# Row maxima of both key parities with one vector operation, masks dealt out by slot, filler rows by one indirect DMA

### What does this kernel compute?

```python
def attn(target):                          # (16, 256, 128)
    q, k, v = split(target @ w_qkv)        # 16 heads of 8
    scores = einsum('bhqd,bhkd->bhqk', q, k) / sqrt(8)
    scores = scores * causal - (1 - causal) * 1e10
    out = softmax(scores) @ v
    return layernorm(out @ w_proj + b_proj + target) * gamma + beta

def ffn(x):                                # rows on their own
    top2_p, top2_i = top_k(softmax(x @ gate_w.T), 2)
    w = top2_p / sum(top2_p)
    y_e = gelu(x @ w1[e] + b1[e]) @ w2[e] + b2[e]      # e in 0..13
    return clip(x + w[0] * y_e[top2_i[0]] + w[1] * y_e[top2_i[1]], -100, 100)

x = layernorm(x + attn(x))
return layernorm(x + ffn(x))
```

### Which lines change?

M becomes one tile of two banks. A unit of maxima now fills both banks, with the matmuls of the two parities (array rows 0 to 63 and 64 to 127) in turns, and one DVE reduction reads all 1,024 columns; an item has 6 units instead of 12, and a fill waits for the reduction before it. Other operations of DVE, POOL and PE are put at other places between the units. The POOL masks head pairs 3 to 6, PE the rest. The filler rows are written by one indirect DMA of 112 pieces of 16 rows, whose positions DVE computes from the counts, issued by POOL between the first and the second of the last item's four scatters.

```diff
-        for p in range(NP // 2):
-            for a in range(2):
-                M_UNITS.append((1, a, 2 * p, 2))
-            if p % 2:
-                for a in range(2):
-                    M_UNITS.append((0, a, 2 * p - 2, 4))
+        M_UNITS = [(1, 0, 2), (1, 2, 2), (0, 0, 4), (1, 4, 2), (1, 6, 2), (0, 4, 4)]
+        SELECTED = (3, 4, 5, 6)
...
         def maxima(t, r, i):
-                after(pe, m_reduced, NM * (t - 2) + i - 1)
-                rows = slice(TILE * a, TILE * a + TILE)
-                bank = M[a]
+                after(pe, m_reduced, NM * (t - 2) + i)
                 for j in range(ng):
-                    pe.matmul(bank[:, j * keys:j * keys + keys], q_stack[rows, b, g0 + j, half * P:half * P + P],
-                              k_stack[rows, b, g0 + j, 0:keys], start=(j == 0), stop=False, skip_group_check=True)
+                    for a in range(2):
+                        rows = slice(TILE * a, TILE * a + TILE)
+                        pe.matmul(M[a][:, j * keys:j * keys + keys], q_stack[rows, b, g0 + j, half * P:half * P + P],
+                                  k_stack[rows, b, g0 + j, 0:keys], start=(j == 0), stop=False, skip_group_check=True)
                 for c in range(2):
+                    for a in range(2):
...
         def reduce(i):
-                    dve.tensor_reduce(row_max[:, (r - 2) % R, a, g0:g0 + ng, half],
-                                      M[a][:, :].rearrange("p (h k) -> p h k", h=ng), X, ALU.max).then_inc(m_reduced, 1)
+                    dve.tensor_reduce(row_max[:, (r - 2) % R, :, g0:g0 + ng, half],
+                                      M_both[:, :].rearrange("p (a h k) -> p a h k", a=2, h=ng), X, ALU.max).then_inc(m_reduced, 1)
...
-        def pad_experts(eng, some):
-            for e in some:
-                at = eng.value_load(pad_row[0:1, e:e + 1], min_val=0, max_val=E * REGION - PADS * P)
-                eng.dma_start(sorted_rows[bass.ds(at, PADS * P)].rearrange("(p j) d -> p j d", j=PADS),
-                              pad[:, :, :]).then_inc(padded, 16)
...
+                        if t == B + 5 and n == 0:
+                            pool.wait_ge(pad_at_done, 1)
+                            pool.wait_ge(iotas, 6)
+                            pool.indirect_dma_start(sorted_rows, bass.IndirectOffsetOnAxis(ap=pad_at[0:E * PIECES, 0:1], axis=0),
+                                                    pad[0:E * PIECES].rearrange("p j d -> p (j d)"), None).then_inc(pieces_sent, 16)
...
+            pe.matmul(G[0:E * PIECES, E:E + 1], seen_wide[:, :, :].rearrange("p e j -> p (e j)"), ones_bf[:, 0:1], start=True, stop=True).then_inc(counts_ready, 1)
...
+            dve.tensor_tensor(pad_at[0:E * PIECES], G[0:E * PIECES, E:E + 1], piece_first[0:E * PIECES], ALU.add).then_inc(pad_at_done, 1)
```

More of the change, by code:

```diff
@@ L51, in transformer_layer @@
     TILES = -(-(2 * N // P + E - 1) // XR) * XR
-    PADS = 1
+    PIECES = 8
+    PIECE = P // PIECES
+    assert E * PIECES <= P
     HR = 3
@@ L123, in transformer_layer @@
         place = sb("place", [P, B, TT, 2], U32)
-        pad = sb("pad", [P, PADS, ROW])
+        piece_no = sb("piece_no", [P, 1], I32)
+        piece_skip = sb("piece_skip", [P, 1])
+        piece_first = sb("piece_first", [P, 1])
+        seen_wide = sb("seen_wide", [P, E, PIECES], BF16)
+        pad_at = sb("pad_at", [P, 1], U32)
         expert_unit = sb("expert_unit", [1, XR])
@@ L206, in transformer_layer @@
         wgt = sb("wgt", [P, NT, 2])
-        rows = sb("rows", [P, XR, ROW])
+        assert PIECE <= XR + YR
+        tile_rows = sb("tile_rows", [P, XR + YR, ROW])
+        rows = tile_rows[:, 0:XR]
+        y_rows = tile_rows[:, XR:XR + YR]
+        pad = tile_rows[:, 0:PIECE]
         rows_t = sb("rows_t", [P, HR, P])
@@ L225, in transformer_layer @@
         S = [ps(f"S{i}", [P, 1024]) for i in range(2)]
-        M = [ps(f"M{i}", [P, 512]) for i in range(2)]
+        M_both = ps("M", [P, 1024])
+        M = [M_both[:, 512 * i:512 * i + 512] for i in range(2)]
         O = ps("O", [P, 512])
@@ L309, in transformer_layer @@
         table = sem("table")
-        pad_rows_done = sem("pad_rows_done")
+        pieces_placed = sem("pieces_placed")
+        pad_at_done = sem("pad_at_done")
+        pieces_sent = sem("pieces_sent")
+        seen_widened = sem("seen_widened")
         tile_f_done = sem("tile_f_done")
@@ L369, in run_chunks @@
                 body(c, c % 2)
-        M_UNITS = []
-        for p in range(NP // 2):
-            for a in range(2):
-                M_UNITS.append((1, a, 2 * p, 2))
-            if p % 2:
-                for a in range(2):
-                    M_UNITS.append((0, a, 2 * p - 2, 4))
+        M_UNITS = [(1, 0, 2), (1, 2, 2), (0, 0, 4), (1, 4, 2), (1, 6, 2), (0, 4, 4)]
         NM = len(M_UNITS)
-        def m_units(u):
-            return range(max(0, 2 * u - 1), min(NM, 2 * u + 1))
+        assert NP == 8
+        SELECTED = (3, 4, 5, 6)
         def s_unit(t, u):
@@ L514, in _ @@
             run(sp, body)
-            sp.wait_ge(pad_rows_done, 1)
-            pad_experts(sp, range(ACT_PADS, E))
             sp.wait_ge(words_done, 2)
@@ L530, in load_rows @@
                             sp.wait_ge(scattered[i], 16 * 2 * TT * len(range(i, B, R)))
-                        sp.wait_ge(padded, 16 * (E + 1))
+                        sp.wait_ge(padded, 16)
+                        sp.wait_ge(pieces_sent, 16)
                     wait_apart(sp, rows_turned, s - XR + 1, ids_copied)
@@ L600, in more_constants, with clear_pad @@
                 pool.iota(tile_no_i[:, :], pattern=[[0, 1]], base=0, channel_multiplier=1).then_inc(iotas, 1)
-                pool.wait_ge(iotas, 4)
+                pool.wait_ge(iotas, 3)
                 pool.affine_select(out=earlier[:, :], in_=earlier[:, :], compare_op=ALU.is_gt, fill=0.0, base=0,
                                    pattern=[[1, P]], channel_multiplier=-1).then_inc(iotas, 1)
+            def clear_pad():
+                pool.memset(pad[:, :, :], 0.0).then_inc(iotas, 1)
+                pool.wait_ge(iotas, 5)
                 pool.memset(pad[:, :, D:ROW].bitcast(U32), 2 * N).then_inc(iotas, 1)
@@ L621, in body @@
                     s, n = s_unit(t, u)
-                    if on(s) and n % 2 == 0:
+                    if on(s) and n in SELECTED:
                         pool.wait_ge(exp_done, NP * s + n + 1)
@@ L629, in body @@
                         last.then_inc(masked, 1)
-                    if u == 4 and on(t - 4):
+                    if u == 6 and on(t - 4):
                         after(pool, ys_done, t - 4)
@@ L640, in body @@
                         pool.tensor_tensor(rstd[:, :], var_eps[:, :], minus_half[:, 0:TT], ALU.pow).then_inc(rstd_done, 1)
+                    for n in scatters(t, u) if on(t - 6) else ():
+                        q = (r - 6) % R
+                        if n == 0:
+                            pool.wait_ge(placed, t - 5)
+                            pool.wait_ge(x2_twice, t - 5)
+                            pool.wait_ge(row_ready, t - 5)
+                        pool.indirect_dma_start(sorted_rows, bass.IndirectOffsetOnAxis(
+                            ap=row_no[:, q * 2 * TT + n:q * 2 * TT + n + 1], axis=0), x2[:, q, n % 2, n // 2], None).then_inc(scattered[q], 16)
+                        if t == B + 5 and n == 0:
[3 more added lines that the diff above has]
+                                                    pad[0:E * PIECES].rearrange("p j d -> p (j d)"), None).then_inc(pieces_sent, 16)
                     if u == (0 if early(t) else 3) and on(t):
@@ L650, in body @@
                         more_constants()
-                    if u == 3 and on(t - 4):
+                    if u == 3 and t == 4:
+                        clear_pad()
+                    if u == 5 and on(t - 4):
                         if t == 4:
@@ L658, in body @@
                                            ALU.add).then_inc(residuals, 1)
[L659 to L667, removed]
             run(pool, body)
@@ L882, in keep_values, with place_pieces @@
                                 O[:, 0:T].rearrange("p (i h d) -> p i h d", i=TT, h=H)).then_inc(v_copied, 1)
+            def place_pieces():
+                dve.wait_ge(iotas, 3)
+                dve.tensor_copy(tile_no[:, :], tile_no_i[:, :]).then_inc(numbered, 1)
+                dve.tensor_scalar(piece_no[:, :], tile_no_i[:, :], PIECES.bit_length() - 1, None,
+                                  ALU.arith_shift_right).then_inc(pieces_placed, 1)
+                dve.wait_ge(pieces_placed, 1)
+                dve.tensor_scalar(piece_skip[:, :], piece_no[:, :], float(REGION - P), None, ALU.mult).then_inc(pieces_placed, 1)
+                dve.wait_ge(pieces_placed, 2)
+                dve.wait_ge(numbered, 3 + E + 2 + XR + 2)
+                dve.scalar_tensor_tensor(out=piece_first[:, :], in0=tile_no[:, :], scalar=float(PIECE), in1=piece_skip[:, :],
```

(66 more changed lines are left out.)

42 lines of the change are left out of this document (12 added, 30 removed).

### What does the profiler show before the change?

The page is one execution under the profiler, slowest core; times in us unless marked ns, Lnnn a source line. Parts: engine busy times, 40 slices in busy tenths (PEclk is TensorE's granted clock), DMA queues, the critical chain, the costliest instruction groups (busy, mean ns, idle before and its releaser), DMA issues. The chain is left out here.

```text
span 482.1 us, 12935 instructions
## 1 busy us (share of the span) xinstructions
PE 388.6 (81%) x4098; PEld 286.1 (59%) x4098; DVE 327.0 (68%) x1107; ACT 282.1 (59%) x672; POOL 298.7 (62%) x468
## 2 busy tenths in 40 slices
PE   3778999998999999999988986313999988995850
PEld 2445666765766676667655644203988877882840
DVE  7365688897788879878987745343677766660592
ACT  2105667765866686678656555203999887850064
POOL 6602345765866776687758486730677777775282
PEclk9999999998999999999999769555999999999795
DMA  3522276663323232323311010062333333321752
GB/s 102 149 58 65 72 212 157 156 139 99 99 75 91 78 93 77 92 75 86 79 37 36 7 36 23 33 103 51 95 98 103 101 91 98 104 60 32 245 160 88
DMA packets 74143, 44.08 MB, mean 91 GB/s; under 512 B 12849, under 2 KB 69955, under 8 KB 74076
## 3 DMA queue, kind: packets, MB, share of 16 engines
q1 hardware_dynamic: 65864, 33.17, 26.7%
q0 software_dynamic: 4544, 8.44, 5.3%
q10 hardware_dynamic: 3668, 1.66, 1.6%
HBM read 18.61 MB, written 12.43 MB: 64 GB/s over the span
## 5 line engine op out<-in xcount | busy, mean ns | idle before, releaser
L903 DVE TENSOR_REDUCE row_max<-M 128x2 f32<-128x512 f32 (+1 forms) x192 | 125.4, 674 | 25.0 <-PE M L1194 24.0
L711 ACT ACTIVATE probs<-S 128x768 f32<-128x768 f32 x128 | 101.9, 811 | 61.7 <-PE S L1163 39.7
L676 POOL DMA_INDIRECT results<-y_rows x78 | 79.0, 1013 | 41.6 <-DVE y_rows L1108 20.8
L1190 PE MATMUL M<-k_stack,q_stack 64*128 64x256 bf16 (+1 forms) x512 | 72.9, 261 | 14.1 <-DVE row_max L903 12.7
L666 POOL DMA_INDIRECT sorted_rows<-x,row_no x64 | 63.9, 998 | 18.0 <-issue 13.5
L627 POOL TENSOR_SCALAR_AFFINE_SELECT probs<-probs 128x256 f32<-128x256 f32 x128 | 50.1, 416 | 32.7 <-ACT probs L711 32.4
L1099 DVE COPY probs<-experts 128x642 f32 x78 | 47.7, 612 | 23.5 <-DVE y_rows L1108 21.7
L1213 PE MATMUL O<-probs,diag 128*32 128x256 f32 (+1 forms) x1024 | 58.6, 350 | 2.8 <-DVE row_chosen L949 2.8
L1194 PE MATMUL M<-ident_fold,mask_m 64*128 64x128 bf16 (+1 forms) x384 | 59.6, 249 | 0.0
L1376 PE MATMUL M<-probs,hT 128*128 128x128 f32 x312 | 51.9, 290 | 8.6 <-DVE y_rows L1108 6.7
L1190 PEld LDWEIGHTS M<-k_stack,q_stack 64*128 64x128 bf16 x512 | 32.3, 98 | 33.0 <-DVE row_max L903 28.8
(11 more groups left out here) (188 smaller groups left out, 706.8 us busy)
## 6 DMA issues: line engine op xcount, KB each, us to landing
q_stack<-diag SPq DMA_DIRECT2D x96, 64.0 KB
rows<-sorted_rows SPq DMA_DIRECT2D x78, 64.5 KB, 1.9
k_stack<-diag SPq DMA_DIRECT2D x78, 64.0 KB
xin<-in_L_attn_target_dram SPq DMA_DIRECT2D x16, 128.0 KB, 2.7
xres<-in_L_attn_target_dram SPq DMA_DIRECT2D x16, 128.0 KB, 2.6
q_stack<-results SPq DMA_DIRECT2D x8, 256.0 KB, 3.2
k_stack<-results SPq DMA_DIRECT2D x8, 256.0 KB, 3.6
out_dram<-probs SPq DMA_DIRECT2D x8, 256.0 KB, 2.3
```

The costliest lines, as they stand in the source:

```text
L676: pool.indirect_dma_start(results, bass.IndirectOffsetOnAxis(ap=y_rows[:, slot, D:ROW].bitcast(U32), axis=0), y_rows[:, slot, 0:D], None, ...
L711: act.activation(probs[:, n].rearrange("p (a q) -> p a q", a=2), S[n % 2][:, :].rearrange("p (a q) -> p a q", a=2)[:, :, 0:T + P], ACT.Exp ...
L903: dve.tensor_reduce(row_max[:, (r - 2) % R, a, g0:g0 + ng, half], M[a][:, :].rearrange("p (h k) -> p h k", h=ng), X, ALU.max).then_inc(m_r ...
L1190: pe.matmul(bank[:, j * keys:j * keys + keys], q_stack[rows, b, g0 + j, half * P:half * P + P], k_stack[rows, b, g0 + j, 0:keys], start=(j ...
```

### What were the times without the change?

| what | value |
|---|---|
| time, median of 3 | 483.81 us (483.76 to 486.06) |
| profiled execution, its own time | 483.85 us |
| its span in the profile | 482.1 us |
| PE, DVE, ACT, POOL busy | 388.6, 327.0, 282.1, 298.7 us |
| first and last start of a maximum reduction | 21.1 and 275.1 us |
| exponentials (8 a step) between 160 and 240 us | 40, so 16.0 us a step |
| PE queue waiting for the reductions, 160 to 240 us | 8.1 us before weight loads, 2.6 us before matmuls |
| one step: x2 transposed into M[0] from, last gate index found at | 207.78, 210.16 us |
| expert and block words written | 320.18 us |

### What happened to the run time?

Change in run time: -2.6%.

The changed kernel took 471.64 us, median of 10 runs (470.38 to 473.21), beside 484.66 us for the kernel before on the same chips; the ratio is 0.9735, with a 95% interval of 0.9707 to 0.9762. The execution that was profiled took 467.73 us, less than any of the ten, so the two spans (482.1 and 466.0 us) lie further apart than the medians.

A forecast was written before the change was run, and what follows sets the result against it. The prediction took PE to set the pace in attention before the change, and the chain of banks to limit the gain after it. 484 us less 10 in attention and 4 in the filler rows gave 470 us, range 458 to 482.

The forecast's parts named there:

- the filler rows: Between attention and experts: with one indirect DMA among the scatters, first load of rows at about 325.5, 4 us less.
- PE sets the pace: Mid-attention, kernel before: PE busy 38.7 of 40 us, DVE behind it at 34.5, a step taking 16.0 us.
- the turns of the parities: PE in attention: maxima matmuls in turns save about 25 us, their masks perhaps 15; 2.5 us of PE time a step.
- The chain through the banks: Attention step: six reductions, fills and handovers 11.4 us, with x2, gate and next fill 14.2; step near 15.2 expected.
- The stalls that were named as the way to a slower kernel: Attention: single M buffer makes PE and DVE wait for each other, step 0.9 us longer, 492 us; chance of slower 0.12.

### Why was the prediction right in its sum and wrong in its first step?

**The outcome.** 484 us became 471.6. Forecast were 470 us, as 10 us in attention and 4 us in the filler rows. Measured in the traces: attention ended 10.6 us earlier, the gap from its end to the first load of rows shrank from 17.4 to 12.9 us, and the expert stage took 1.0 us less. (The two profiled executions lie 16.1 us apart, the medians 13.0.)

**The main cause** is the shorter step of attention, 16.26 to 15.48 us, and what held it was VectorE's reductions and its fixed order, not PE. Over five even steps DVE's work fell by 0.27 us a step and its idle time by 0.51. The work: the reductions, 192 of 512 columns at 125.4 us in all, are 96 of 1,024 at 116.8, 0.54 us a step less; with two reductions a unit put back in the changed kernel the step was 15.75 us. The idle time: PE does the output projection ahead of the values now, and DVE no longer stands 0.84 us a step for it; but it stands 1.1 us for the gate logits where it had stood 0.4, so at the end of a step its waits fell only from 6.1 to 5.6 us in five steps. The longer wait has its place in the banks: before, x2 was turned into the first bank (at 207.78) while the second waited for its reduction (at 207.89); now the turning (at 204.56) begins after the last reduction has read both (203.03 to 204.26). The other idle time that went is before the reductions (3.7 to 2.3 us in five steps) and before the sums of the softmax (1.2 us to none). With the projection put back behind the values, and the gate logits ahead of the turned shifts, the changed kernel had a step of 16.13 us and took 476.5 us: then DVE has both waits.

The effects of undoing single parts (0.27 and 0.65 us, 0.15 for the dealing of the masks, 0.47 for the parities in turns) add up to 1.54 us, twice the gain of 0.78. They are not shares: each was measured in the changed kernel, and the gain also contains what the change costs, as the longer wait for the gate, 0.7 us a step. That this makes up the difference is argued, not shown.

**The step that failed: "PE sets the pace".** The prediction took this from PE's busy time, 38.7 of 40 us, and read the whole of attention's gain as PE work removed and partly given back. PE's busy time did fall, by 31.6 us and more than forecast in the maxima and their masks (132.5 to 72.0 us, where about 40 us less was forecast). But with the 384 mask matmuls of the maxima left out of the kernel before, PE had 1.2 us less to do a step and the kernel took 482.0 us against 482.6, a ratio of 0.9975 (0.9932 to 1.0018). With half of each reduction left out of the same kernel it took 468.3 us. So the reductions held the step and this part of PE's work did not. Halving took 3.2 us of reduction off a step, by 192 x (674 - 410 ns) / 16, and the step gave only 0.77 before something else held it; PE, busy 94% of the time then, is the likely one, untested. The Trainium skill says in "Perfetto Trace Analysis", section "Identifying the Most-Contended Engine", that matmul busy share is not a good measure of how close one is to the roofline, because pipelined PE instructions look smaller in the trace. The runs here agree that it misleads, from the other side: a stretch 97% busy could lose 1.2 us of PE work a step and the kernel's time stayed within the noise.

**The term that was right for a wrong reason: the turns of the parities.** The prediction compared the maxima matmuls (72.9 us) with the score matmuls (47.7 us, parities in turns) and credited the order of issue. With one parity issued wholly after the other in the changed kernel they took 46.0 us, in turns 40.0. So of the 32.9 us most does not come from the order. What had kept the parities apart before was most likely that a fill had to wait for the reduction of its own bank: with the reductions halved and nothing else changed, the maxima of the kernel before took 61.7 us instead of 72.9. "TensorEngine Tiling (Array Packing)", section "Key Properties", in the Trainium skill states that different tiles can run weight loads and matmuls in parallel, and this trace agrees.

**The chain through the banks** (reduction, fill, reduction, and at the end of a step x2 and the gate in the same banks) was forecast at 14.2 us, and a step at 15.2 with some room for DVE's other work. A reduction was put at 1.2 us and measured 1.216; a fill at 0.55, and in the changed kernel it runs from 209.94 to the reduction's start at 210.49. These rows of the changed kernel bound the parts of one step:

```profile
193.21 1.20 DVE L922 TENSOR_REDUCE row_max<-M 128x4 f32<-128x1024 f32 x1
...
203.03 1.23 DVE L922 TENSOR_REDUCE row_max<-M 128x8 f32<-128x1024 f32 x1 [0.23 <-PE M L1207]
...
206.46 0.26 DVE L1033 MAX8 top_v_all<-M 128x8 f32<-128x14 f32 x2 [1.11 <-PE M L1268]
...
208.69 1.20 DVE L922 TENSOR_REDUCE row_max<-M 128x4 f32<-128x1024 f32 x1
```

From the first reduction to the sixth it is 9.82 us, where five links of 1.9 make 9.5; from the sixth to the first of the next step 5.66, where 1.9 + 2.4 + 0.4 make 4.7. So most of what the plain chain lacked, 1.0 of 1.3 us, lies in the stretch with x2 and the gate. The step was forecast 0.8 us shorter and became 0.78 us shorter, but from 16.26 to 15.48 instead of from 16.0 to 15.2: both ends were 0.3 us too low, and that they cancel is luck. That the chain now binds is shown by two runs: with the parities one after the other, which lengthens only the fills, the step grew to 15.95 us; with the reductions of the changed kernel halved it fell to 14.31 us, and the kernel took 449.7. The stalls that were named as the way to a slower kernel are there (PE waits 33.3 us before its maxima matmuls, 12.7 before), and the step is shorter all the same.

**The filler rows** were put at 4 us. With the 14 DMAs back in the changed kernel the gap was 16.2 us, against 12.9: 3.3 us. The other 1.2 us of the 4.5 the traces show belong to something else: in the kernel before, the load went out 5.3 us after the last filler was issued, with the same fillers in the changed kernel 4.3 us after. The fillers' median time from issue to landing was 4.6 us there and 3.4 to 3.6 here, which is about that difference; why they landed sooner no run shows. The forecast's own picture, the last scatter as before and the load 5.0 us after it starts, held only in its sum: the last scatter starts 9.82 us after the last x2 copy instead of 8.17, the indirect DMA (1.24 us from its start to the next scatter) being ahead of it, and the load follows 3.11 us after. 13.2 us after the copy were forecast and 12.9 measured, by two misses that cancel.

**What stays open.** That the early projection pays only together with DVE's new order is argued from two timelines: alone in the kernel before, the moves made the step 16.44 us, with 0.85 us of waiting before the first reduction and 0.88 before the gate. The pair was not tried alone, and neither was the single pair of banks without the new orders. The 10.6 us of attention are no sum of even steps either. The changed kernel reaches its first x2 copy 0.77 us later (76.82 against 76.05 us), is 0.5 us ahead at the sixth and 4.4 at the eleventh, and gains the other 6.2 us in the last five intervals, where the kernel before had two long stretches at half clock (about 264 to 270 and 281 to 290 us) and the changed one shorter ones. That the traces match the forecast 10 us is therefore in part chance.

### What carries over to other kernels?

A high busy share of PE is no proof that it sets the pace: take matmuls away without touching the waits, or halve the other engine's operation, and see which moves the step. With engines that run in fixed orders, a wait is removed only when what comes next in the waiting engine's order is ready too; moving a producer earlier alone can just shift the wait by one operation. Giving up double buffering for fewer, larger operations came out ahead here together with the new orders (it was not tried alone), but then fills and reductions weigh directly on the step: 0.38 us a step more of reduction cost 0.27 us.

### What did the runs show of the hardware?

A maximum over PSUM costs by its columns and a fixed part: 410 ns for 256 columns, 674 for 512, 685 and 1,216 for 512 and 1,024 in the fused form. Worked out from these, it is about 1.04 ns a column and some 0.14 us on top. "Perfetto Trace Analysis", section "Optimizing Scalar/DVE Operations", in the Trainium skill gives about 125 ns of busy time for each DVE operation on PSUM and says that profiled durations show about twice that. The 0.14 us, taken from profiled durations, is near the first figure and not near the second.

The granted TensorE clock fell to its lower level, 1.2 GHz, several times within attention in both kernels. Each of the two falls below came right behind a wait of PE for a reduction: between the two windows of a pair PE was busy 0.34 of 1.80 us in the kernel before (262.00 to 263.80) and 0.12 of 1.00 us in the changed one (256.60 to 257.60). Windows of the kernel before, then of the changed one:

```profile
258.00:262.00 4.00, 3.62 (x53) 2.64 (x53) 2.46 (x13) 3.51 (x7) 3.47 (x5) 1.00 0.29 91
263.80:269.80 6.00, 5.89 (x60) 3.35 (x60) 4.52 (x12) 0.81 (x1) 1.89 (x4) 0.50 0.00 0
```

```profile
254.00:257.00 3.00, 1.61 (x38) 1.17 (x32) 2.76 (x9) 2.05 (x4) 2.54 (x7) 1.00 0.17 49
257.70:260.60 2.90, 2.83 (x36) 1.52 (x38) 2.41 (x7) 0.00 (x0) 1.12 (x2) 0.50 0.00 0
```

The step around it took 18.2 us before (257.27 to 275.51) and 16.0 us after (251.39 to 267.40), where an even one takes 16.26 and 15.48. The interval behind it, with nearly the same instructions of PE in both, met a second fall in the kernel before and none in the changed one:

```profile
275.51:291.05 15.54, 13.39 (x139) 7.54 (x137) 7.14 (x32) 9.33 (x19) 12.32 (x22) 0.67 0.13 41
```

```profile
267.40:278.88 11.48, 9.02 (x137) 5.67 (x133) 6.09 (x29) 9.29 (x19) 10.13 (x19) 1.00 0.13 38
```

So such an episode costs from 0.5 to some 3 us, an estimate from these pairs (15.54 - 11.48 less the 0.78 of a step), and comparisons of single traces are safe only between steps at full clock.
